# Mixture-of-experts stage: the fixed walk over 80 slot blocks replaced by a list of 71 blocks computed on the chip

### What does this kernel compute?

```python
def _L1_ffn_ref(h, gate_w, gate_b, w1, b1, w2, b2):
    CAPACITY_FACTOR = 1.25
    B, L, D = h.shape                      # 32, 1024, 128
    E = gate_w.shape[1]                    # 8
    T = B * L
    C = max(1, math.ceil(CAPACITY_FACTOR * T / E))     # 5120
    x = h.reshape(T, D)
    probs = jax.nn.softmax(x @ gate_w + gate_b, axis=-1)
    idx = jnp.argmax(probs, axis=-1)
    prb = jnp.take_along_axis(probs, idx[:, None], axis=1)[:, 0]
    one_hot = jax.nn.one_hot(idx, E, dtype=jnp.float32)
    pos = (jnp.cumsum(one_hot, axis=0) * one_hot).sum(-1).astype(jnp.int32) - 1
    kept = pos < C
    pos_safe = jnp.where(kept, pos, C)
    buf = jnp.zeros((E, C, D), dtype=h.dtype).at[idx, pos_safe].set(x, mode='drop')
    hmid = jax.nn.relu(jnp.einsum('ecd,edf->ecf', buf, w1) + b1[:, None, :])   # f = 512
    ybuf = jnp.einsum('ecf,efd->ecd', hmid, w2) + b2[:, None, :]
    pos_g = jnp.minimum(pos, C - 1)
    y_tok = ybuf[idx, pos_g] * (prb * kept)[:, None]
    return jnp.nan_to_num(y_tok.reshape(B, L, D), nan=0.0, posinf=10000.0, neginf=-10000.0)

# in reference():
t = t + _L1_ffn_ref(_ln_t(t), gate_w, gate_b, w1, b1, w2, b2)
```

### Which lines change?

- VectorE works out a list `where` of 71 entries (`USED`, 32768 / 512 + 7) after routing: for each entry the number of a block that holds tokens, and its expert. Entries left over name an extra blank block at the end of `slots_x`. A small TensorE matmul sums the tokens of each expert first.
- The expert stage loops over the 71 entries in one loop on each engine. SyncE reads block and expert numbers into registers (`value_load`) and issues plain DMAs.
- Weights are loaded for every entry: one row of 1156 numbers for each of 128 partitions (w1, b1, w2, b2 in one DMA, 592 KB) in place of separate loads for each expert.
- For every block ScalarE copies the high part of w1, all four groups of ReLU, and w2 with b2 into a separate buffer; VectorE computes the low part of w1 for every block and does no ReLU.
- GpSimd no longer waits for its last routing scatter; SyncE still does.

```diff
@@ -28,12 +28,13 @@
 TILES = HW // P
 FF, E = 512, 8
 FT = FF // P
-FA, FV = FT - 1, 1
 CAP = -(-5 * B * HW // (4 * E))
 BLOCK = 512
 BLOCKS = CAP // BLOCK
 BT = BLOCK // P
 SLOTS = E * CAP
+USED = B * HW // BLOCK + E - 1
+W_ROW = 2 * FF + FT + C
 ROW = C + 16
 WARM = 6
 LN_EPS = 1e-5
...
@@ -161,10 +162,10 @@
     d["wqkv"] = np.concatenate([W_q.T, W_k.T, W_v, np.tile(W_v[0:1], (P, 1))], 1)
     d["gate_w"] = gate_w
     d["gate_b"] = np.tile(gate_b[None, :], (P, TILES))
-    d["w1"] = w1
-    d["b1"] = b1.reshape(E, FT, P).transpose(2, 0, 1).reshape(P, E * FT)
-    d["w2"] = w2.reshape(E, FT, P, C)
-    d["b2"] = np.tile(b2.reshape(1, E * C), (P, 1))
+    d["w_rows"] = np.concatenate([w1, b1.reshape(E, FT, P).transpose(0, 2, 1),
+                                  w2.reshape(E, FT, P, C).transpose(0, 2, 1, 3).reshape(E, P, FT * C),
+                                  np.tile(b2.reshape(E, 1, C), (1, P, 1))], 2)
+    d["blocks"] = np.concatenate([np.tile(np.arange(USED)[None, :], (P, 1)), np.tile(np.arange(BLOCKS)[None, :] * BLOCK, (P, 1))], 1)
 
     eye = np.eye(P, dtype=np.float32)
     same = np.tile(np.eye(DS, dtype=np.float32), (G, G))
...
@@ -372,13 +375,12 @@
 
         exp_scope = ExitStack()
         es = lambda n, s, dt=F32: sb(n, s, dt, exp_scope)
-        w1 = es("w1_sb", [P, 2, FF])
+        es("where_kept", [P, USED, 2], I32)
+        wr = es("wr", [P, 2, W_ROW])
         w1p = es("w1p", [P, 2, 2, FF], F32R)
-        w2 = es("w2_sb", [P, 2, FT, C])
-        b1 = es("b1_sb", [P, E * FT])
-        b2 = es("b2_sb", [P, E * C])
+        w2 = es("w2_sb", [P, 2, FF + C])
         xe = es("xe", [P, 2, BT, ROW])
-        meta = es("meta", [P, E * BLOCKS * BT, 2])
+        meta = es("meta", [P, USED * BT, 2])
         ids = es("ids", [P, 2, BT], I32)
         xet = es("xet", [P, 2, 2, BLOCK], F32R)
         hm = es("hm", [P, 2, FT, BLOCK])
...
@@ -602,43 +605,38 @@
                 sp.dma_start(y_rows[bass.ds(i, 1), :, :].rearrange("n p w -> p (n w)"), zeros[:, :]).then_inc(y_zero, 16)
             sp.wait_ge(y_zero, 16 * CHUNKS)
 
+            x_blocks = slots_x.rearrange("(n p j) c -> n p (j c)", j=BT, p=P)
+
+            def load_weights(n, s):
+
+                wait_at_least(sp, w2_ready, n - 1)
+                wait_at_least(sp, w1_lo, n - 1)
+                e = sp.value_load(where[0:1, bass.ds(n, 1), 1], min_val=0, max_val=E - 1)
+                sp.dma_start(wr[:, s, :], d["w_rows"][bass.ds(e, 1), :, :].rearrange("e p w -> p (e w)")).then_inc(wr_ld[s], 16)
+
+            def load_tokens(n, s):
+
+                wait_at_least(sp, xe_full, n - 1)
+                wait_at_least(sp, meta_ready, n - 1)
+                at = sp.value_load(where[0:1, bass.ds(n, 1), 0], min_val=0, max_val=E * BLOCKS)
+                sp.dma_start(xe[:, s, :, :].rearrange("p j c -> p (j c)"),
+                             x_blocks[bass.ds(at, 1), :, :].rearrange("n p w -> p (n w)")).then_inc(xe_ld[s], 16)
+
+            sp.wait_ge(where_ready, 1)
+            for n in range(2):
+                load_weights(n, n)
             sp.wait_ge(scat_st, B * TILES * 16)
-            sp.wait_ge(route_done, 1)
-            sp.dma_start(b1[:, :], d["b1"]).then_inc(eb_ld, 16)
-            sp.dma_start(b2[:, :], d["b2"]).then_inc(eb_ld, 16)
-            x_blocks = slots_x.rearrange("(n p j) c -> n p (j c)", j=BT, p=P)
-
-            def load_block(n, s):
-                sp.dma_start(xe[:, s, :, :].rearrange("p j c -> p (j c)"), x_blocks[bass.ds(n, 1), :, :].rearrange("n p w -> p (n w)")).then_inc(xe_ld[s], 16)
-
-            def load_weights(e, s):
-                sp.dma_start(w1[:, s, :], d["w1"][bass.ds(e, 1), :, :].rearrange("e k n -> k (e n)")).then_inc(ew_ld[s], 16)
-                sp.dma_start(w2[:, s, :, :], d["w2"][bass.ds(e, 1), :, :, :].rearrange("e f k n -> k (e f) n")).then_inc(ew_ld[s], 16)
-
-            def next_blocks(n0, pairs):
-
-                with sp.Fori(0, pairs) as i:
-                    for s in range(2):
-                        n = n0 + i * 2 + s
-                        sp.wait_ge(xe_full, n + 1)
-                        sp.wait_ge(meta_ready, n + 1)
-                        load_block(n + 2, s)
-
-            load_block(0, 0)
-            load_weights(0, 0)
-            load_block(1, 1)
-            load_weights(1, 1)
-            next_blocks(0, BLOCKS // 2)
-            with sp.Fori(0, E // 2 - 1) as ep:
+            for n in range(2):
+                load_tokens(n, n)
+            with sp.Fori(0, USED // 2 - 1) as i:
                 for s in range(2):
-                    n0 = ep * (2 * BLOCKS) + (1 + s) * BLOCKS
-                    sp.wait_ge(d_full, n0 + 2)
-                    load_weights(ep * 2 + s + 2, s)
-                    next_blocks(n0, BLOCKS // 2)
-            next_blocks((E - 1) * BLOCKS, BLOCKS // 2 - 1)
+                    load_tokens(i * 2 + 2 + s, s)
+                    load_weights(i * 2 + 2 + s, s)
+            load_tokens(USED - 1, 0)
+            load_weights(USED - 1, 0)
 
             for s in range(2):
-                sp.wait_ge(y_st[s], 16 * BT * (E * BLOCKS // 2))
+                sp.wait_ge(y_st[s], 16 * BT * ((USED + 1 - s) // 2))
             y_images = y_tok.rearrange("(b p k) c -> b p (k c)", k=TILES, p=P)
 
             def load_image(b, p):
...
@@ -873,42 +871,33 @@
             nc.scalar.activation(ex[:, 0, 0:1], rank[:, 0:1], ACT.Exp)
             all_turns(act, turn)
 
-            act.wait_ge(eb_ld, 32)
             act.sem_inc(xet_hi, 2)
-            act.sem_inc(hm_a, FA)
-
-            def high_weights(e_loads, s):
-
-                act.wait_ge(ew_ld[s], e_loads)
-                copy(w1p[:, s, 0, :], w1[:, s, :]).then_inc(w1_hi, 1)
-
-            def block(n, s, loads, e):
+            act.sem_inc(hm_a, FT)
+
+            def block(n, s, loads):
+                act.wait_ge(wr_ld[s], loads)
+                wait_at_least(act, u_full, n * FT - FT)
+                copy(w1p[:, s, 0, :], wr[:, s, 0:FF]).then_inc(w1_hi, 1)
                 act.wait_ge(xe_full, n + 1)
                 copy(xet[:, s, 0, :], bank(s)).then_inc(xet_hi, 1)
                 act.wait_ge(xe_ld[s], loads)
                 act.sem_inc(act_chain, 1)
                 copy(meta[:, bass.ds(n * BT, BT), :], xe[:, s, :, C:C + 2]).then_inc(meta_ready, 1)
-                for f in range(FA):
+                for f in range(FT):
                     act.wait_ge(u_full, n * FT + f + 1)
                     if f == 0:
                         act.wait_ge(d_full, n + 1)
                     act.sem_inc(act_chain, 1)
-                    nc.scalar.activation(hm[:, s, f, :], bank(2 + f), ACT.Relu, bias=b1[:, bass.ds(e * FT + f, 1)]).then_inc(hm_a, 1)
-
-            def expert(ep, we, last):
-                e = ep * 2 + we
-                with act.Fori(0, BLOCKS // 2) as i:
-                    for s in range(2):
-                        block(e * BLOCKS + i * 2 + s, s, e * (BLOCKS // 2 * 16) + i * 16 + 16, e)
-                if not last:
-                    high_weights(ep * 32 + 32 + 32 * we, 1 - we)
-
-            high_weights(32, 0)
-            with act.Fori(0, E // 2 - 1) as ep:
-                for we in range(2):
-                    expert(ep, we, False)
-            for we in range(2):
-                expert(E // 2 - 1, we, we == 1)
+                    nc.scalar.activation(hm[:, s, f, :], bank(2 + f), ACT.Relu, bias=wr[:, s, FF + f:FF + f + 1]).then_inc(hm_a, 1)
+                act.wait_ge(y_free, n + 1)
+                copy(w2[:, s, :], wr[:, s, FF + FT:W_ROW]).then_inc(w2_ready, 1)
+
+            for n in range(2):
+                block(n, n, 16)
+            with act.Fori(0, USED // 2 - 1) as i:
+                for s in range(2):
+                    block(i * 2 + 2 + s, s, i * 16 + 32)
+            block(USED - 1, 0, (USED // 2) * 16 + 16)
 
             with act.Fori(0, B // 2) as i:
                 for p in range(2):
...
@@ -1214,6 +1203,9 @@
 
             all_turns(pe, turn)
 
+            pe.wait_ge(carry_ready, 1)
+            mm(ps[:, 4, 0:E], ones[:, :], carry[:, :], start=True, stop=True).then_inc(total_full, 1)
+
             def block_in(n, s, turn):
 
                 pe.wait_ge(xe_ld[s], turn * 16 + 16)
...
@@ -1223,57 +1215,39 @@
                     ins = nc.tensor.transpose(ps[:, s, j * P:(j + 1) * P], xe[:, s, j, 0:C], ident)
                 ins.then_inc(xe_full, 1)
 
-            def up(n, s, we):
+            def up(n, s):
+                pe.wait_ge(w1_lo, n + 1)
                 pe.wait_ge(xet_lo, n + 3)
                 for f in range(FT):
-                    if f < FA:
-                        pe.wait_ge(hm_a, n * FA + f + 1)
-                    else:
-                        pe.wait_ge(hm_v, n * FV + f - FA + 1)
-                    three(bank(2 + f), lambda h: w1p[:, we, h, f * P:(f + 1) * P], lambda h: xet[:, s, h, :], True, True).then_inc(u_full, 1)
-
-            def down(n, s, we):
-                pe.wait_ge(hm_a, n * FA + 2 * FA)
```

(188 more changed lines are left out.)

### Where does the old version spend its time?

The page is one execution under the profiler, slowest core; times in us unless marked ns, Lnnn a source line. Parts: engine busy times, 40 slices in busy tenths (PEclk is TensorE's granted clock), DMA queues, the critical chain, the costliest instruction groups (busy, mean ns, idle before and its releaser), DMA issues. The chain is left out here.

```text
span 2842.8 us, 53922 instructions
## 1 busy us (share of the span) xinstructions
PE 2451.4 (86%) x16096; PEld 2073.7 (73%) x16096; DVE 1965.7 (69%) x4134; ACT 1112.9 (39%) x1600; POOL 1407.8 (50%) x1257
## 2 busy tenths in 40 slices
PE   3779731979969999999999999999959999999955
PEld 0222211757757999999999999999958888888944
DVE  4899975966656676666766666767626777777843
ACT  3654443357742333333333333333313333333423
POOL 1775511656653454555445455544444566655620
PEclk9888955999988999999999999999979999999965
DMA  8451636012224000000000000000003222222258
GB/s 195 115 134 73 263 76 135 0 45 74 74 102 185 18 16 12 15 17 17 17 17 15 12 16 17 15 13 14 10 10 96 73 72 76 74 63 65 79 188 302
DMA packets 86642, 199.63 MB, mean 70 GB/s; under 512 B 21185, under 2 KB 26309, under 8 KB 85504
## 3 DMA queue, kind: packets, MB, share of 16 engines
q1 hardware_dynamic: 57344, 133.12, 15.9%
q10 hardware_dynamic: 10752, 33.04, 3.7%
q0 software_dynamic: 18432, 32.34, 3.4%
HBM read 100.58 MB, written 96.99 MB: 70 GB/s over the span
## 5 line engine op out<-in xcount | busy, mean ns | idle before, releaser
L1970 POOL DMA_INDIRECT slots_x<-xg,sslot x256 | 254.0, 992 | 503.6 <-DVE sslot L1722 366.7
L1131 PE MATMUL ps<-va,pt 128*128 128x129 f32 x4096 | 498.0, 274 | 0.0
L842 ACT ACTIVATE pt<-ps 128x512 f32<-128x512 f32 x512 | 299.7, 597 | 482.9 <-PE ps L930 468.6
L1131 PEld LDWEIGHTS ps<-va,pt 128*128 128x128 f32 x4096 | 480.6, 191 | 3.5
L1994 POOL DMA_INDIRECT y_tok<-ye,ids x320 | 322.1, 1006 | 240.2 <-DVE ye L1785 144.9
L1665 DVE TENSOR_REDUCE nmax<-ps 128x1 f32<-128x1024 f32 x256 | 305.6, 1214 | 14.7 <-PE ps L1142 11.8
L1241 PE MATMUL ps<-w_sb,hm 128*128 128x128 f32 x2560 | 304.1, 278 | 0.0
L1241 PEld LDWEIGHTS ps<-w_sb,hm 128*128 128x128 f32 x2560 | 297.7, 195 | 0.1
L928 PE MATMUL ps<-qt,xt 128*128 128x256 f32 x1024 | 295.7, 289 | 1.5 <-DVE qt L1730 1.4
L930 PE MATMUL ps<-qt,xt 128*128 128x256 f32 x1024 | 288.7, 282 | 0.0
L929 PE MATMUL ps<-qt,xt 128*128 128x256 f32 x1024 | 288.5, 282 | 0.0
(11 more groups left out here) (306 smaller groups left out, 5410.7 us busy)
## 6 DMA issues: line engine op xcount, KB each, us to landing
slots_x<-p SPq DMA_DIRECT2D x80, 288.0 KB, 2.2
xe<-slots_x SPq DMA_DIRECT2D x80, 288.0 KB, 2.8
xin<-in_x SPq DMA_DIRECT2D x32, 512.0 KB, 3.3
y_tok<-zeros SPq DMA_DIRECT2D x64, 256.0 KB, 2.1
hm<-y_tok SPq DMA_DIRECT2D x32, 512.0 KB, 4.8
out<-ot ACTq DMA_DIRECT2D x32, 512.0 KB, 4.6
xc<-in_x SPq DMA_DIRECT2D x48, 256.0 KB, 5.6
res<-xc SPq DMA_DIRECT2D x32, 256.0 KB, 6.6
```

Source lines behind the costliest of these rows:

```text
L842: nc.scalar.activation(pt[:, qq % 2, 2 * kp:2 * kp + 2, :], ps[:, 4 + kp % 2, :].rearrange("p (k n) -> p k n", k=2), ACT.Exp).then_inc(exp ...
L1131: ins = mm(ps[:, 6 + q % 2, 0:C + 1], pt[:, q // 2 % 2, k, q % 2 * P:(q % 2 + 1) * P], va[:, k, :], start=(k == 0), stop=(k == TILES - 1))
L1970: g.indirect_dma_start(slots_x, bass.IndirectOffsetOnAxis(sslot[:, k:k + 1], 0), xg[:, k, :], None, bounds_check=SLOTS - 1, oob_is_err=Fal ...
```

### What were the times without the change?

| what | value |
|---|---|
| time, median of runs | 2836.67 us |
| profiled execution, its own time | 2844.57 us |
| span of that execution in the trace | 2842.8 us |
| mean granted TensorE clock | 0.928 of full speed |
| PE (TensorE matmul) busy | 2451.4 us (86%) |
| DVE (VectorE) busy | 1965.7 us (69%) |
| ACT (ScalarE) busy | 1112.9 us (39%) |
| POOL (GpSimd) busy | 1407.8 us (50%) |
| DMA | 199.63 MB, mean 70 GB/s |

### Did it help?

The kernel now needs 3.0% less time.

The kernel after took 2757.09 us (median of four executions) against 2838.65 us before, which is 81.6 us less; 2763 us had been forecast, in a range of 2742 to 2795. One of the four took 5233.31 us, for a reason that no trace shows, and without it the others (2751.97, 2754.62 and 2759.56 us) have a median of 2754.62 us, which is 84.0 us less than before and a ratio of 0.9704 with a 95% interval of 0.9682 to 0.9725.

A forecast was written before the change was run, and what follows sets the result against it. TensorE was taken to bound the expert stage: 71 x 6.81 = 484 us plus 10 us makes 494 against 568, a gain of 74 us, with start and tail unchanged. Predicted time 2763 us, range 2742 to 2795.

The forecast's parts named there:

- TensorE bounds the stage: Expert stage: TensorE sets the pace at 6.81 us a block and stays the limit, narrowly, after the change.
- the forecast of the stage: Expert stage after: 71 x 6.81 = 484 us plus 10 us makes 494 against 568, a gain of 74 us.
- The 23 us over 80 clean periods: Expert stage before: 568 us is 23 us over 80 clean periods, put down to slow first block and changes of expert.
- ScalarE's longer chain: Each block: ReLUs, copies and VectorE's 0.69 take 5.4 us, ending at 2630.1, just ahead of the matmul at 2630.45.
- Weights land in about 4.5 us: Each block's weight load: 592 KB takes about 4.5 us plus register load and issue, fitting about 7 us narrowly.
- the 10 us allowed for late loads and the slow first block: Expert stage after: 10 us added to 484 us for occasional late loads and the slow first block.
- Start and tail stay as they are: Outside the expert stage: no change, as the list is worked out while the last routing scatters drain.
- The strongest case for the other side: Weight load taking 10 us in all: block 8.25 us, stage 586, kernel about 2855; chance of slower 0.05.

### Why was the prediction right?

The main cause of the gain, 81.6 us by the medians and 85.1 us by the profiled spans, is TensorE's time in the expert stage, in two parts. Nine blocks fewer give 9 x 6.78 = 61.0 us (6.78 being the mean of three successive periods after, 2402.07 to 2422.41). Six stalls at the changes of expert, which are gone, give 26.3 us. The sum, 87.3 us, answers to the stage's own 568.0 - 480.5 = 87.5. Two smaller terms cancel in it: from the first `up` to the third it took 13.3 us before and 17.5 after, 4.3 us lost, and about as much was won by the other periods, 6.84 us on average without the stalls before and 6.78 after. The spans differ by 85.1 us, as the parts outside the stage are 2.4 us longer after. Both parts were tested alone: the kernel before with nothing but its token load put ahead of the weight loads gained 27 us with all 80 blocks kept, and the new kernel with ten blank entries more took 2820.7 us, its expert stage 65.0 us longer than with 71 entries.

- **TensorE bounds the stage, at 6.81 us a block, before and after.** This held. The period after was 6.78 us, though ScalarE and VectorE split the weights for every block now. The count was off by one: between the first start of an `up` matmul and the last lie 70 periods and the 2.2 us within the last `up`, not 71 periods, which makes the forecast of the stage 4.6 us too high.
- **The 23 us over 80 clean periods before come from the slow first block and from the changes of expert.** The changes of expert were right, the first block was not: counted as 79 periods and 2.2 us, the excess is 27.8 us, of which the six stalls are 26.3, and the first period took 6.43 us, less than a clean one. The forecast named no mechanism. It is an order on SyncE: at each change of expert it waited for the old expert's last `down` before it loaded weights needed ten blocks later, and the token load behind it, needed 2.8 us after that `down`, stood in the same queue. TensorE waited 18.9 us in all for these token loads. With the token load put first it did not wait, and the stage shrank by 26.8 us.
- **What the stalls cost beyond the waits.** Behind four of the six stalls `down` took 4.70 to 5.37 us in place of 3.74, and the granted clock of those stretches was 0.92 to 0.94 of full speed, where it was 1.00 in the same stretches without the stalls. Behind the other two `down` took 3.74 us and the granted clock was 1.00. The Trainium skill says in "TensorE: Matmul & The Clock Gate", section "What's actually happening", that "the default state is throttled, and activity releases the throttle". The trace agrees in kind for four of the six stalls, with 1.00 in the stretch from 2214 to 2236 us without the stall and 0.92 with it; the other two stalls, at 1.00, show no throttling.
- **ScalarE's longer chain ends just ahead of the matmul that needs it.** This held in the steady loop: estimated 0.3 us ahead, measured 0.43. The 640-column copy, estimated at 0.75 us, took 0.73. It did not hold at the start, where no `down` and no transposes stand between the first two `up`: there TensorE waited 3.43 us for the chain.
- **Weights land in about 4.5 us plus register load and issue, with little to spare, and late loads cost up to 10 us.** This step was mis-sized. 0.82 us passed from the end of the copy that frees the buffer to the issue, register load included, and 3.7 us to landing. ScalarE came back to the buffer 6.67 us after that copy's end, so 2.1 us were spare. No late load cost anything in the steady loop, and with 512 KB more in front of every weight load but the first two the kernel took 2753.05 us in one execution. Of the 10 us allowed for late loads and the slow first block, 4.0 us were used, all at the start (17.5 us in place of two periods of 6.78). The forecast of the stage, 494 us, was 13.5 us too high: about 6.0 for the allowance, 4.6 for the count of periods and 2.3 for the period of 6.78 us in place of 6.81. The Trainium skill, in "DMA: Bandwidth & Descriptors", section "Anatomy of one DMA — SWDGE (gpsimd) path", gives a fit for DMAs issued by GpSimd of 2.0 us and the bytes at 436 GB/s; for the 591,872 bytes of a weight load that would be an estimate of 3.4 us. These loads, issued by SyncE, landed in 3.7.
- **Start and tail stay as they are.** Nearly: from the last slot numbers on VectorE (2118.45 before, 2120.73 after) to the first `up` it took 21.3 us before and 19.9 after, and from the last `up` to the end 135.0 and 136.6. The list of blocks is ready at 2126.65 us, before the last routing scatter is issued at 2131.69, and hides behind the scatters.

The strongest case for the other side, a weight load of 10 us that would have paced the loop, was wrong by a factor of two on the load: 0.82 + 3.7 = 4.5 us.

### What carries over to other kernels?

Where one engine is busy in every period, work units are worth their full period on it, blank or not; a list of the units in use, worked out on the chip, buys that as long as the per-unit loads stay inside the period. Before such a rewrite, look for periodic waits in the steady loop: about 27 us of the gain here came from an order of loads that a move of one load ahead of a wait mends. A queue that issues loads for near and for far use should not wait for a far buffer in front of a near load. Give an inserted copy that frees a load buffer early its due: it cost ScalarE 0.73 us of spare time, and the weight load had 6.67 us from the copy's end to the next reading of the buffer. Without the copy the buffer would be in use until the end of `down` (2409.10 us in the block shown, 2.6 us after the copy's end), an estimate from the timeline that no run tested.

### What did the runs show of the hardware that was not expected?

A stall of about 3 us of TensorE was dearer than its wait: four of six were followed by `down` products at 4.70 to 5.37 us in place of 3.74, with 0.92 to 0.94 as the granted clock, and two (waits of 2.77 and 3.43 us) were not. The length of the wait does not tell the two kinds apart here: the waits of the four were 3.09, 3.41, 3.13 and 3.08 us. A wait of 3.43 us ahead of the second block showed both: in the kernel after most of that block's `up` matmuls took 0.63 us (granted clock 0.73 from 2148 to 2160 us), and with ten entries more 0.39 us (1.00 over the same stretch). With 512 KB more to load for each block, the kernel moved 112.35 MB in the 480 us of the stage, a mean of 234 GB/s against about 160 GB/s without these loads, and TensorE's period behind the first two blocks stayed at 6.78 us in all but four cases.
